# Rows of x in the order (step in block, block), and two pieces of VectorE's work on GpSimd

## The edit

Within a chunk, columns (and rows of x) stand in the order (step in block, block) in place of time. x is loaded, and the output stored, through rearranged access patterns, each in two transfers of 64 rows. The buffers for the convolution have seven rows of 16 columns; the three rows ahead are copied by ScalarE, one column of them from the chunk before and fifteen from the chunk itself (`prep_earlier`), after both parts of x are there. On GpSimd, `delta_outputs` has one more addition per group, and the experts' low part xT_l is subtracted there. ScalarE's staging copies are split in two where two strides no longer merge. Some small tiles share memory, and the causal mask is reordered once.

```diff
-        xnT_h = sb("xnT_h", [128, B, KC - 1 + CH], F32R)
-        xnT_l = sb("xnT_l", [128, B, KC - 1 + CH], F32R)
+        xnT = sb("xnT", [128, 2, B, KC - 1 + BS, NB], F32R)
+        xnT_h, xnT_l = [xnT[:, part].rearrange("p b r n -> p b (r n)") for part in range(2)]
+        xnT_rows = xnT[:].rearrange("p s b r n -> p (s b) r n")
...
+            def by_block(rows, half):
+                return rows[CH * half:CH * half + CH].rearrange("(n j) f -> j n f", j=BS)
+            def rows_in(dst, c, loaded):
+                for half in range(2):
+                    sp.dma_start(dst[CH * half:CH * half + CH], by_block(d["x"][c], half)).then_inc(loaded, 16)
...
-            by_step = wv[:].rearrange("p f (n j) -> p f j n", j=BS)
-            k_step = pin[:, 0].rearrange("p d (n j) -> p d j n", j=BS)
-            q_step = q_p[:].rearrange("p d (n j) -> p d j n", j=BS)
-            turned = q_t[:].rearrange("p (n j) d -> p n j d", j=BS)
+            by_step = wv[:].rearrange("p f (j n) -> p f j n", j=BS)
+            k_step = pin[:, 0].rearrange("p d (j n) -> p d j n", j=BS)
+            q_step = q_p[:].rearrange("p d (j n) -> p d j n", j=BS)
+            turned = q_t[:].rearrange("p (j n) d -> p j n d", j=BS)
...
                 tt(rows[:, :, HD // 2:HD], rows[:, :, 0:HD // 2], rows[:, :, HD // 2:HD], ALU.add).then_inc(o_part, 1)
+                pool.wait_ge(o_part, at + GROUP_OPS - 1)
+                tt(rows[:, :, 3 * HD // 4:HD], rows[:, :, HD // 2:3 * HD // 4], rows[:, :, 3 * HD // 4:HD], ALU.add).then_inc(o_part, 1)
...
+            def moe_split(n):
+                pool.wait_ge(xT_ready, n + 1)
+                tt(xT_l[:], xfT[:], xT_h[:].bitcast(F32), ALU.subtract).then_inc(xT_rest, 1)
...
                     moe_add(n, 5)
+                if out and ahead:
+                    moe_split(i - 1)
                 delta_outputs(i, 2)
...
-                nc.scalar.activation(nw[late].rearrange("p n a d j -> p (n a) d j"),
-                                     wv[:, 0:HD, t].rearrange("p d (x j) -> p x d j", j=2), ACT.Copy, scale=-1.0).then_inc(staged, 1)
+                for a in range(BS // 2):
+                    last = nc.scalar.activation(nw[late][:, :, a], steps[:, a, n, 0:HD], ACT.Copy, scale=-1.0)
+                last.then_inc(staged, 1)
...
+            def prep_earlier(c):
+                act.wait_ge(xnT_rest, c + 1)
+                nc.scalar.copy(xnT_rows[:, :, 0:KC - 1, 1:], xnT_rows[:, :, BS:, 0:NB - 1]).then_inc(halo_kept, 1)
...
-                    pe.wait_ge(xnT_ready, c + 1)
                     pe.wait_ge(xnT_rest, c + 1)
+                    pe.wait_ge(halo_kept, 2 * c + 1)
...
-                             [(KC * z + k, slice(k, k + CH)) for k in range(KC)]).then_inc(projected, 1)
+                             [(KC * z + k, slice(NB * k, NB * k + CH)) for k in range(KC)]).then_inc(projected, 1)
...
-            def moe_route(n, split=False):
+            def moe_route(n):
                 pe.wait_ge(xfT_ready, n + 1)
-                if split:
-                    pe.wait_ge(xT_rest, n + 1)
...
-                red(o_p[:, :, BS * first:BS * end].rearrange("p m t -> p t m"),
+                red(o_p[:].rearrange("p m (j n) -> p n j m", j=BS)[:, first:end],
                     oq_mem[:, oq_size * (g % 2):oq_size * (g % 2) + (end - first) * BS * HD * (HD + 1)].rearrange(
-                        "p (t m d) -> p t m d", m=HD, d=HD + 1)[:, :, :, HD // 2:], AX_X, ALU.add).then_inc(o_summed, 1)
+                        "p (t m d) -> p t m d", m=HD, d=HD + 1)[:, :, :, 3 * HD // 4:], AX_X, ALU.add).then_inc(o_summed, 1)
...
-                elif at == (13, 0):
-                    if out and dense:
-                        moe_split(o, bank[:, MB, :])
```

More of the change, by code:

```diff
@@ L126, in build @@
         square_sumf = sb("square_sumf", [128, J])
-        xnT_h = sb("xnT_h", [128, B, KC - 1 + CH], F32R)
-        xnT_l = sb("xnT_l", [128, B, KC - 1 + CH], F32R)
+        xnT = sb("xnT", [128, 2, B, KC - 1 + BS, NB], F32R)
+        xnT_h, xnT_l = [xnT[:, part].rearrange("p b r n -> p b (r n)") for part in range(2)]
+        xnT_rows = xnT[:].rearrange("p s b r n -> p (s b) r n")
         sig = sb("sig", [128, 3, NT])
         qkv = sb("qkv", [128, 3, NT])
-        beta_T = sb("beta_T", [H, NT])
+        phi_mem = sb("phi_mem", [128, 2 * NT])
+        beta_T = phi_mem[0:H, 0:NT]
+        wo_a = phi_mem[:, NT:NT + D]
         squares = sb("squares", [128, J, D])
@@ L136, in build @@
         pin = sb("pin", [128, 2, HD, CH])
-        beta_p = sb("beta_p", [128, CH])
+        beta_p = phi_mem[:, NT + D:NT + D + CH]
         q_p = sb("q_p", [128, HD, CH])
@@ L141, in build @@
         kk = sb("kk", [128, HD, PAIRS, NB])
-        kdot = sb("kdot", [128, PAIRS, NB])
+        kdot = phi_mem[:, NT + D + CH:NT + D + CH + PAIRS * NB].rearrange("p (k n) -> p k n", k=PAIRS)
         wv_part = sb("wv_part", [128, 2 * HD, BS - 1, NB])
@@ L173, in build @@
         beaten = sb("beaten", [128, J, E * E + E])
+        causal_rows = beaten[:, 0, 0:CH]
         above = beaten[:, :, 0:E * E].rearrange("p j (e f) -> p j e f", e=E)
@@ L193, in build @@
         x_keep = x_in
-        phi_min = sb("phi_min", [128, 2, NT])
+        phi_min = phi_mem[:].rearrange("p (r t) -> p r t", r=2)
         phi_k = sb("phi_k", [128, B, 2, CH])
@@ L367, in build @@
         WEIGHTS = [(w1, d["w1"]), (wo_a[:], d["wo_a"]), (onorm[:], d["onorm"]), (wg[:], d["wg"]),
-                   (w2[:], d["w2"]), (causal[:], d["causal"]),
+                   (w2[:], d["w2"])] + [(causal_rows[CH * half:CH * half + CH], d["causal"][0:CH].rearrange("(n j) t -> j n t", j=BS))
+                                        for half in range(2)] + [
                    (state_mask[:], d["state_mask"]), (head_mask[:], d["head_mask"]), (wqk_b[:], d["wqk_b"]),
@@ L375, in build @@
         PRE_OPS = 2 + (BS - 1) + 2 * (BS - 1)
-        GROUP_OPS = BS + 4
+        GROUP_OPS = BS + 5
         NG = len(O_GROUPS)
@@ L416, in load_x @@
                     sp.wait_ge(xn_ready, taken)
-                sp.dma_start(x_in[:].rearrange("p j d -> p (j d)"), d["x"][c]).then_inc(x_loaded, 16)
+                rows_in(x_in[:].rearrange("p j d -> p (j d)"), c, x_loaded)
             def first_x(c):
                 sp.wait_ge(xn_ready, J)
-                sp.dma_start(x_in[:].rearrange("p j d -> p (j d)"), d["x"][c]).then_inc(x_loaded, 16)
+                rows_in(x_in[:].rearrange("p j d -> p (j d)"), c, x_loaded)
             def store_qkv(c, z, stored):
@@ L507, in load_xr @@
                     sp.wait_ge(added, added_to)
-                sp.dma_start(x_r[:].rearrange("p j d -> p (j d)"), d["x"][c]).then_inc(xr_loaded, 16)
+                rows_in(x_r[:].rearrange("p j d -> p (j d)"), c, xr_loaded)
             def heads_out(c):
@@ L536, in store_out @@
                 sp.wait_ge(mixed, MIXES * (n - N1) + E + half)
-                sp.dma_start(out[dense_route(n) - NCH][:, D * part.start:D * part.stop], x2[:, part].rearrange("p j d -> p (j d)")
-                             ).then_inc(last_stored, 16)
+                for b in range(2):
+                    sp.dma_start(by_block(out[dense_route(n) - NCH], b)[:, :, D * part.start:D * part.stop],
+                                 x2[CH * b:CH * b + CH, part].rearrange("p j d -> p (j d)")).then_inc(last_stored, 16)
             sp.dma_start(wtap[:, KC:2 * KC], d["conv"][:, KC:2 * KC]).then_inc(taps_loaded[0], 16)
@@ L595, in _ @@
             sp.wait_ge(v_stored, 16 * NCH)
-            sp.dma_start(qkv[:, 2], d["x"][NCH - 1]).then_inc(xr_loaded, 16)
+            rows_in(qkv[:, 2], NCH - 1, xr_loaded)
             def pads(g):
@@ L652, in store_sparse @@
                 else:
-                    sp.dma_start(out[r - NCH], at).then_inc(out_stored, 16)
+                    for b in range(2):
+                        sp.dma_start(by_block(out[r - NCH], b), at[CH * b:CH * b + CH]).then_inc(out_stored, 16)
             load_mid(1)
@@ L790, in _ @@
             sp.wait_ge(x2_stored, 16 * N1)
-            sp.wait_ge(last_stored, 2 * 16 * (len(DENSE) - N1))
-            sp.wait_ge(out_stored, 16 * len([r for r in SPARSE if r >= NCH]))
+            sp.wait_ge(last_stored, 2 * 2 * 16 * (len(DENSE) - N1))
+            sp.wait_ge(out_stored, 2 * 16 * len([r for r in SPARSE if r >= NCH]))
         @block.gpsimd
@@ L798, in _ @@
             nc.gpsimd.memset(one_col[:], 1.0).then_inc(go, 1)
-            nc.gpsimd.memset(xnT_h[:, :, 0:KC - 1].bitcast(F32), 0.0).then_inc(pool_ready, 1)
-            nc.gpsimd.memset(xnT_l[:, :, 0:KC - 1].bitcast(F32), 0.0).then_inc(pool_ready, 1)
+            nc.gpsimd.memset(xnT_rows[:, 0:B, 0:KC - 1, 0].bitcast(F32), 0.0).then_inc(pool_ready, 1)
+            nc.gpsimd.memset(xnT_rows[:, B:2 * B, 0:KC - 1, 0].bitcast(F32), 0.0).then_inc(pool_ready, 1)
             nc.gpsimd.memset(eps_ln[:], LN_EPS).then_inc(pool_ready, 1)
@@ L915, in moe_finish, with step1 @@
                 tt(x_odd[:], x_odd[:], even[:], ALU.add).then_inc(odd_added, 1)
```

(68 more changed lines are left out.)

9 lines of the change are left out of this document (4 added, 5 removed).

## The computation

```python
y = sum(xp[:, k:k + L, :] * w[:, k] for k in range(4))      # short convolution of q, k, v
def step(S, inp):                                            # delta rule, 16 heads of 8
    q_t, k_t, v_t, b_t = inp
    v_new = (v_t - einsum('bhd,bhdm->bhm', k_t, S)) * b_t[..., None]
    S = S + einsum('bhd,bhm->bhdm', k_t, v_new)
    o_t = einsum('bhd,bhdm->bhm', q_t, S)
    return (S, o_t)
x = x + delta(layernorm(x));  x = x + experts(layernorm(x))
x = x + linear_attention(layernorm(x));  x = x + experts(layernorm(x))
```

## Baseline

| | |
|---|---|
| median of 3 runs | 743.66 us |
| profiled execution, its span | 744.59 us, 742.9 us |
| busy: PE, DVE, ACT, POOL | 612.9, 596.8, 480.2, 471.1 us |
| first half, until about | 415 us |
| granted TensorE clock from 46 to 140 us, from 140 to 324 us | 0.68 to 0.69, 1.00 |
| ScalarE copy of 128x512 from a bank (L1184) | 595 ns |

### Its profile

The page is one execution under the profiler, slowest core; times in us unless marked ns, Lnnn a source line. Parts: engine busy times, 40 slices in busy tenths (PEclk is TensorE's granted clock), DMA queues, the critical chain, the costliest instruction groups (busy, mean ns, idle before and its releaser), DMA issues.

```text
span 742.9 us, 17594 instructions
## 1 busy us (share of the span) xinstructions
PE 612.9 (83%) x5488; PEld 495.3 (67%) x5488; DVE 596.8 (80%) x1698; ACT 480.2 (65%) x1270; POOL 471.1 (63%) x494
## 2 busy tenths in 40 slices
PE   4926365797988979887677889989999999979797
PEld 3615153685877858766566558868887887957776
DVE  4499989899999999999978778888887888654335
ACT  3984748799797996957357657465584736563442
POOL 2027999699898998989918714425617633672534
PEclk9966666999999999999889999999999999999999
DMA  6231221303213031130020234345546645665732
GB/s 232 74 75 57 59 72 46 100 16 90 67 38 114 14 74 61 42 99 15 0 71 2 93 107 127 112 136 165 166 142 172 179 135 152 192 165 140 202 102 79
DMA packets 106767, 74.01 MB, mean 100 GB/s; under 512 B 44992, under 2 KB 94656, under 8 KB 106432
## 3 DMA queue, kind: packets, MB, share of 16 engines
q1 hardware_dynamic: 102080, 63.58, 30.2%
q0 software_dynamic: 4608, 9.45, 4.7%
HBM read 45.47 MB, written 27.53 MB: 98 GB/s over the span
## 4 chain that ended last, share of the span: by engine, by line
PE 31%; ACT 5%; DVE 4%; issue 3%; DMA 3%; SPq 2%; POOL 2%; DVEq 0%; ACTq 0%; POOLq 0%
PE bank L2139 6%; PE bank L2118 5%; PE bank L2042 4%; PE bank L2011 3%; PE bank L2167 2%; PE bank L1874 2%; ACT prod_mem L1316 2%; PE bank L2109 2%; PE bank L2048 1%; PE bank L1846 1%; POOL s_xs L961 1%; ACT wv L1356 1%; DMA hid<-in_w 1%; PE bank L2062 1%; SPq L632 1%
## 5 line engine op out<-in xcount | busy, mean ns | idle before, releaser
L1846 PE MATMUL bank<-w,hid 128*128 128x128 f32 x768 | 102.4, 290 | 23.8 <-DVE y_even L2730 13.2
L1846 PEld LDWEIGHTS bank<-w,hid 128*128 128x128 f32 x768 | 97.5, 204 | 34.2 <-ACT hid L1184 11.2
L893 POOL TENSOR_TENSOR oq_mem<-hist_mem,q_t 128x384 f32<-128x384 f32 (+1 forms) x96 | 101.4, 1090 | 0.0
L1184 ACT ACTIVATE hid<-bank 128x512 f32<-128x512 f32 x112 | 62.4, 595 | 36.4 <-PE bank L1826 35.7
L2139 PE MATMUL bank<-w,wv 128*128 x448 | 62.4, 282 | 12.0 <-ACT wv L1356 10.9
L2139 PEld LDWEIGHTS bank<-w,wv 128*128 128x128 f32 x448 | 54.4, 191 | 19.0 <-issue 18.5
L2598 DVE TENSOR_REDUCE hist_mem<-hist_mem 128x64 f32<-128x320 f32 x128 | 62.2, 486 | 3.4
L976 POOL DMA_INDIRECT qkv<-s_ys,back_at x32 | 30.4, 949 | 52.4 <-DMA s_ys<-q_t 25.9
L1754 PE MATMUL bank<-xnT_h,wtap_h 128*128 128x512 f32 x104 | 49.6, 477 | 15.2 <-DVE qkv L2552 6.1
L2588 DVE TENSOR_REDUCE u<-prod_mem 128x32 f32<-128x288 f32 x128 | 57.6, 450 | 3.4
L1824 PE MATMUL bank<-xT_h,w_h 128*128 128x512 f32 x112 | 50.3, 449 | 11.9 <-ACT hid L1184 11.6
(11 more groups left out here) (302 smaller groups left out, 1749.0 us busy)
## 6 DMA issues: line engine op xcount, KB each, us to landing
hid<-in_w SPq DMA_DIRECT2D x72, 128.0 KB
s_qkv<-qkv SPq DMA_DIRECT2D x24, 256.0 KB, 2.6
pin<-s_xs SPq DMA_DIRECT2D x76, 64.0 KB
pin<-s_qkv SPq DMA_DIRECT2D x16, 256.0 KB, 2.8
kk<-in_w SPq DMA_DIRECT2D x30, 128.0 KB
s_ys<-q_p SPq DMA_DIRECT2D x28, 128.0 KB
s_ys<-q_t SPq DMA_DIRECT2D x28, 128.0 KB
s_xs<-zeros SPq DMA_DIRECT2D x40, 64.0 KB
```

The source lines that it names most:

```text
L893: tt(oq[:, :, j, :, 0:HD], s_at, bc(turned[:, n, j], 2, HD), ALU.mult).then_inc(o_part, 1)
L1184: nc.scalar.activation(hid[:, e % 2, f], bank[:, ZB + f, :], ACT.Relu).then_inc(hid_ready, 1)
L1846: last = nc.tensor.matmul(bank[:, y_bank(e, wide), tokens], hid[:, e % 2, f, tokens], w2[:, e, f], start=(f == 0), stop=(f == FC - 1))
```

## Forecast, written ahead of the run

VectorE was taken to set the pace of the steady delta-rule stages, and GpSimd to bind them after the change. 743.7 us, less 11 for shorter stages, plus 2.5 of added costs, gave 735 us, range 726 to 745.

## On the chip

New time over old: 1.0778, so slower.

The kernel after takes 803.51 us (median of 10 runs, 799.11 to 808.5) against 746.97 us in the same comparison (740.75 to 752.22). The ratio is 1.0778, 95% interval 1.0735 to 1.0821: 7.8% slower (the two medians by themselves give 1.0757). The forecast was 735 us, range 726 to 745.

What follows compares the result with a forecast made beforehand.

Steps and rivals of the forecast that it cites:

- The moves it was built on: Steady delta-rule stages: part of the output-term sum and the low part xT_l go from VectorE to GpSimd, 17 us in all.
- ScalarE gains some 1.5 us of small copies a stage, within its slack: Steady delta-rule stages: ScalarE's added small copies, some 1.5 us a stage, fit within its slack.
- The first projection waits for one more ScalarE copy, 2 us: Start of the kernel: the first projection waits for an added ScalarE copy behind a tap round, an estimated 2 us.
- GpSimd's work: Steady stage: GpSimd takes on 4 us, saves 3 to 3.5 through contiguous operands, and needs about 43.2 us.
- The second fold: Added GpSimd addition of output terms: 384 elements cost about half of 1.82 us; twice and a smaller one, some 2.8 us.
- The sum behind it: GpSimd's solve and key and query products, if all come near 2.4 ns an element, save 3 to 3.5 us.
- 1.1 us of waiting: GpSimd in a steady stage: waits for keys and kdot take it from 43.2 to some 44.3 us.
- The rival of the forecast: GpSimd ignores stride, needs 46.5 us a stage, VectorE waits, kernel about 750 us; no chance of its own given.
- GpSimd would then bind the stage: Steady stage becomes bound by GpSimd at some 44.3 us and shrinks by 1.7 us rather than 2.5.
- VectorE's savings: VectorE loses 1.07 us a stage in eight stages of output sums and 1.4 us in six of low part: 17 us.
- The sums: VectorE's sums of output terms: 960 elements become 576 and 640 become 384, saving 0.40, 0.40 and 0.27 us.
- the term of 11 us: Delta-rule phase: steady stages shrink by 1.7 us each, about 11 us over the phase.

## Afterwards

### Why the prediction was wrong

The forecast was 735 us, 1.2% faster; the kernel takes 803.5, 7.8% slower than the one before. The moves it was built on did happen as operations; what it left out, or put down as slack, set the end.

**The main cause: two prices of the new column order.** First, a convolution over columns in the new order needs fifteen columns copied on the same buffer, and this ScalarE copy, 0.78 us long, was issued behind two relus and the centring of another chunk, and began 5.3 us after ScalarE's own write of the rows that it copies had ended. TensorE takes its work in order and has the projection next. It stood 3.7 us, did the projection in 5.3 us instead of 2.9 at a granted clock of 0.60, ScalarE idled 7.7 us for what came behind, and stages 2 to 4 took 54.6 to 56.4 us instead of 46.4. With the copy alone moved up the queue they took 49.2 to 49.8 us, and the kernel 782.7 us, 20.8 less (18 by the ratios to the kernel before). Second, x and the output go through transfers that walk 64 rows in four groups of sixteen. With rows laid out by the host and plain transfers the kernel took 780.1 us, 23.4 less (22 by the ratios); with both edits 765.6. It is mainly the walk and not the doubled number: with the copy moved and two plain transfers of 64 rows each it is 768.9 us, with the walk 782.7.

**"ScalarE gains some 1.5 us of small copies a stage, within its slack"** is the step that failed in the stages. It added up durations and did not ask where the copy stands in the queue, who waits for it, and what the wait does to the clock. The amount was also low: 0.78 us for the copy and 2.0 us for the staging (twice 0.38, 0.23 and 0.39), since a split copy of 128 elements takes 390 to 412 ns, nearly as long as the 397 to 433 ns of the one of 256 that it halves, and the strided copy of the keys 594 ns in place of 364. The staging alone, put into the kernel before with 1.2 of those 2.0 us, cost 4.4 us (ratio 1.0051, interval 1.0017 to 1.0084).

**The transfers were not in the sum at all.** They are the second step that failed: the forecast read the diff for engines only, and put them at nothing. The first statistics of x started at 7.1 us with the walk and at 4.2 with plain transfers, and the recurrence's first multiplication at 61.9 and 54.9. At the end, stores of the results stood in SyncE's queue ahead of the stores of expert outputs that the last gathers need. Three arrays of results took 5.7 us to issue, 1.4 us in the kernel before, and the store of expert outputs behind them 7.4 us to land, on the chain that ended last. The last four stores took 5.5 us to land. For four of these microseconds the mean share of the 16 DMA engines stood between 0.22 and 0.28, and the rate between 76 and 97 GB/s; with one plain transfer of 128 rows in place of each pair the tail took 1.8 us at a share of 0.43 and 142 GB/s. The Trainium skill ("DMA: Bandwidth & Descriptors", Why a DMA increments its semaphore by 16 and not by 1) says that the number of engines of a transfer is the largest up to 16 that divides the slowest dimension of both access patterns; by that rule a walk of [4, 16, row] gets four engines, an estimated share of 0.25. The trace's 0.22 to 0.28 agree with it, though the records don't name the engine, so the count itself wasn't seen.

**"The first projection waits for one more ScalarE copy, 2 us"** came out as forecast. With plain transfers and the copy in place TensorE's first projection waits for that copy and starts at 13.4 us, not 11.5, and the recurrence's first multiplication at 54.9 us, not 53.1: 1.8 us, of which about 0.5 is the longer staging by ScalarE just ahead of it. The other 7.0 us of the late start are the transfers'.

**GpSimd's work was judged nearly right, its waits were not.** It was to gain from contiguous operands, and it did: the solve of 768 elements fell from 2225 to 1817 ns, the key products of 384 from 1662 to 1002, the query products of 256 from 1148 to 725. The second fold costs 1027 ns (0.9 was forecast), the low part 1280. Its busy time in a stage went from 42.5 to 42.8 us, where 43.2 was forecast. The sum behind it has a slip that did little harm: 2.4 ns for each of the 4352 elements of the solve and the products would save 4.7 us a stage, not 3 to 3.5; 3.8 were measured. And to get from 43.2 to 44.3 us it allowed 1.1 us of waiting, though GpSimd stood 2.1 us a stage ahead of the solve alone (10.5 over five) in the kernel before, and 2.9 in the kernel after. The Trainium skill ("GPSIMD Engine Reference", Performance pitfalls for Q7 kernels) says that reads with a step above 8 bytes cost about half as much again per element; here steps of 16 bytes became 4, and the products had taken 1.58 to 1.66 times, the solve 1.22 times as long: the products agree roughly, the solve gains less. The rival of the forecast, a GpSimd that doesn't care about stride, falls. That GpSimd would then bind the stage isn't borne out either: it is busy 42.8 of 54.6 us, and 42.9 of 49.5 with the copy moved and plain transfers.

**VectorE's savings were real and were worth nothing.** The sums fell from 1147 to 757 ns and from 811 to 549, as computed. But the forecast took VectorE as the bound of a stage whose other engines were busy 41 to 42.5 of 46 us. With the low part gone VectorE came sooner to the copy of the logits behind it, and there it waited for TensorE, 1.8 us a stage (8.9 over five) where it had not waited before: more than the 1.4 us that the low part and its wait had taken. With the copy moved and plain transfers VectorE waited 22.9 us in five stages, and 10.7 with both pieces back on it: 12.2 us more waiting for 7.0 us less work. With the two pieces back the kernel is 7.6 us faster (757.95 against 765.59), the opposite sign of the term of 11 us. TensorE also waits for the low part, once 4.9 us just ahead of stage 2, because GpSimd gets to it 9 us after its input is ready. That the 7.6 us arise by these waits is read from the traces; the two moves were not tried one by one.

**What stays open.** With the copy moved, plain transfers and both pieces back on VectorE the kernel is still 1.7% (12.7 us) above the one before. By the profiles 3 us of it lie ahead of the recurrence's first multiplication (56.2 against 53.1 us), 6 us in stages 2 to 6 and 4 us in the second half. The staging copies account for about 3 us of the part in the stages. The second half is 4 to 5 us longer than in the one profile of the kernel before also in the run where only the staging copies of the first half were changed, so that part may belong to that one profile; the rest was not isolated. How much of the 20.8 us of the misplaced copy is the wait and how much the lower clock behind it was not separated either.

### What to carry to other kernels

Ask of every operation that a new layout adds who waits for it and what stands ahead of it in its engine's queue, before adding up durations: a copy of 0.8 us in the wrong place cost about 20 us. Price the transfers of a new layout as well, keep the slowest dimension of a transfer long, or let the host lay the rows out. When all engines are busy for 41 to 43 of 46 us, work moved from the fullest to the next has to be looked at as waits: ask what the relieved engine meets next, and who waits for the piece where it now stands.

### What was not expected of the hardware

- A transfer of 64 rows walked as four groups of sixteen is much slower to land than one of 64 consecutive rows of the same bytes: the last four took 5.5 us, at 76 to 97 GB/s and a DMA share of 0.22 to 0.28 for four of them, against 2.1 us for four plain ones.
- GpSimd's elementwise products on float32 lose 37 to 40% of their time when the step falls from 16 to 4 bytes (1662 to 1002 ns, 1148 to 725 ns).
- On ScalarE, halving a copy hardly shortens it: 128 elements took 390 to 412 ns in the change's layout, 256 took 397 to 433 ns in one operation before. The halves in the old column order took 278 and 315 ns.
- TensorE came back from two waits (3.7 and 2.2 us within 8.4 us, busy for 3.5) at a granted clock of 0.60, and the twelve matmuls behind took 5.3 us in place of 2.9.
